# Expert steps that begin with the first quarter, and routing weights ahead of the down product

**Profiler page.** How to read it: one execution, slowest core, us unless ns; L and a number is a source line. 1 busy time by engine, 2 the same in 40 slices (tenths; PEclk the granted TensorE clock), 3 DMA queues, 4 the chain that set the end, 5 groups by cost and what they waited for, 6 DMA issues and landing times. The chain is left out here.

```text
span 495.4 us, 8395 instructions
## 1 busy us (share of the span) xinstructions
PE 394.3 (80%) x2865; PEld 311.0 (63%) x2879; DVE 374.5 (76%) x1168; ACT 207.1 (42%) x445; POOL 168.6 (34%) x277
## 2 busy tenths in 40 slices
PE   3566788888877976377349577899999999999992
PEld 1344555666655744344248466888888888888881
DVE  1587889999999732388866779678679778778775
ACT  2223557567665665275223346142223223322220
POOL 8600324223322424166422232112243333334332
PEclk9978999999999988587759978589899999999997
DMA  6910000000000000000000000000001001001001
GB/s 205 294 50 3 3 3 4 1 3 4 1 5 2 2 3 0 2 1 1 1 0 0 2 0 0 1 1 2 0 2 42 1 1 43 1 0 43 2 1 42
DMA packets 10474, 9.61 MB, mean 19 GB/s; under 512 B 1984, under 2 KB 9408, under 8 KB 10432
## 3 DMA queue, kind: packets, MB, share of 16 engines
q1 hardware_dynamic: 10432, 9.08, 6.1%
HBM read 6.79 MB, written 2.10 MB: 18 GB/s over the span
## 5 line engine op out<-in xcount | busy, mean ns | idle before, releaser
L1032 POOL TENSOR_TENSOR act_lo<-act_in,act_hi 128x256 fp32r<-128x256 f32 x72 | 51.7, 739 | 101.8 <-ACT act_hi L1124 51.9
L497 DVE TENSOR_REDUCE mx<-abank 128x2 f32<-128x512 f32 (+1 forms) x96 | 65.4, 686 | 5.5 <-PE abank L654 3.8
L335 POOL TENSOR_SCALAR_AFFINE_SELECT probs<-probs 128x1024 f32<-128x1024 f32 x32 | 35.3, 1104 | 93.5 <-ACT probs L406 93.5
L406 ACT ACTIVATE probs<-bbank 128x512 f32<-128x512 f32 x96 | 56.9, 604 | 23.8 <-PE bbank L668 23.6
L1433 PE MATMUL mm<-hT_hi,w_hi 128*128 128x512 f32 x144 | 59.2, 411 | 0.0
L1433 PE MATMUL mm<-hT_hi,w_lo 128*128 128x512 f32 x144 | 58.3, 405 | 0.0
L1433 PE MATMUL mm<-hT_lo,w_hi 128*128 128x512 f32 x144 | 58.3, 405 | 0.0
L1361 DVE SCALAR_TENSOR_TENSOR x<-dn,w,x 128x256 f32<-128x256 f32 x128 | 53.1, 477 | 1.3 <-PE dn L1433 0.9
L1342 DVE SCALAR_TENSOR_TENSOR half<-half,mm 128x512 f32<-128x512 f32 x36 | 24.6, 684 | 29.7 <-ACT half L1128 29.6
L654 PE MATMUL abank<-kT,qT 128*128 128x128 bf16 (+1 forms) x256 | 39.5, 260 | 7.7 <-DVE qT L553 5.1
L1124 ACT CAST act_hi<-act_in 128x512 fp32r<-128x512 f32 x36 | 22.3, 618 | 47.8 <-DVE act_in L1346 47.8
(11 more groups left out here) (232 smaller groups left out, 940.7 us busy)
## 6 DMA issues: line engine op xcount, KB each, us to landing
x<-in_L_attn_x SPq DMA_DIRECT2D x8, 256.0 KB, 4.2
out<-x SPq DMA_DIRECT2D x8, 256.0 KB, 2.3
w<-in_L_ffn_w_down SPq DMA_DIRECT2D x1, 1024.0 KB, 10.2
w_nat<-in_L_attn_W SPq DMA_DIRECT2D x1, 512.0 KB, 6.3
e0w<-in_L_ffn_expert_w SPq DMA_DIRECT2D x1, 256.0 KB, 5.3
qT<-nmT SPq DMA_DIRECT2D x16, 12.0 KB
e0b<-in_L_ffn_expert_b SPq DMA_DIRECT2D x1, 128.0 KB, 5.6
w<-in_L_ffn_sw_gate SPq DMA_DIRECT2D x1, 128.0 KB, 4.0
```

The costliest lines, as they stand in the source:

```text
L335: pool.affine_select(out=part, in_=part, compare_op=ALU.is_ge, fill=0.0, base=0, pattern=[[0, 8], [1, P]], channel_multiplier=-1).then_inc ...
L406: act.activation(probs[:, u, k % 6, :], bbank[n % 3][:, :], ACT.Exp, scale=SCALE).then_inc(b_exp, 1)
L497: dve.tensor_reduce(mx[:, t, par, pairs[0]:pairs[-1] + 1], abank[n % 2][:, :].rearrange("p (h s) -> p h s", h=len(pairs)), AX.X, ALU.max). ...
L1032: pool.tensor_tensor(act_lo[:, i % 2, at].bitcast(F32R), act_in[:, i % 2, at], act_hi[:, i % 2, at], ALU.subtract).then_inc(lo_ok, 1)
```

**Starting point.**

| | before |
|---|---|
| median of 3 runs | 494.44 us (492.51 to 496.15) |
| profiled execution | 497.08 us, span 495.4 us |
| PE busy | 394.3 us (80%) |
| DVE busy | 374.5 us (76%) |
| ACT busy | 207.1 us (42%) |
| POOL busy | 168.6 us (34%) |

**Task.**

```python
x = _layernorm(x + _L0_attn_ref(x, ...))
x = _layernorm(x + _L0_ffn_ref(x, ...))          # each expert takes its top 128 tokens
# L1_attn: gates, values = split(x @ W.T + b); hidden = scan(sigmoid(gates), tanh(values))
x = _layernorm(x + _L1_attn_ref(x, L1_attn_W, L1_attn_b))
# L1_ffn:
h = _rmsnorm(x, rms_weight); ht = h.reshape(-1, d)
probs = softmax(ht @ router_w)
topv, topi = top_k(probs, 2); topv = topv / sum(topv)
w_dense = zeros((t, e)); w_dense[t, topi] = topv
g = einsum('td,edf->tef', ht, w_gate); u = einsum('td,edf->tef', ht, w_up)
eo = einsum('tef,efd->ted', silu(g) * u, w_down)
moe = einsum('te,ted->td', w_dense, eo)
sh = silu(ht @ sw_gate) * (ht @ sw_up) @ sw_down
x = _layernorm(x + moe + sh)
```

**Modification.** The order of stages is written out: an `opening` up to the first quarter's router, then the expert steps at once, with the rest of the other quarters' middles `beside` them. The RMS factor is worked out from the variance (a second row of `rstd` and `shift`), so that squares and their mean are gone. The routing weights are transposed, written to DRAM, and read back as a row broadcast to all partitions (`wb`, three buffers). VectorE multiplies the up product by it (`uw`), and the product with the gate is split: the early half on VectorE, the late half on GpSimd. The nine down products of a quarter accumulate in PSUM and are added to x once. On GpSimd the low part of an expert's input moves one step later.

```diff
-ON_DVE = 3
-BEGIN = (0, 1, 3, 5)
-FIRST_EXPERT = 13
+ON_DVE = (2, 0, 2)
+WB = 3
...
+        opening = (((ADD, 0), (STAT0, 0)), ((ADD, 1), (NORM, 0), (STAT0, 1)), ((TURN, 0), (NORM, 1), (ADD, 2)),
+                   ((LIN0, 0), (STAT0, 2)), ((LIN1, 0), (Y0_LAST, 3)), ((TURN, 1), (SCAN, 0), (ADD, 3)),
+                   ((HID, 0), (LIN0, 1), (NORM, 2)), ((SCALE1, 0), (LIN1, 1), (STAT0, 3)), ((TURN1, 0), (SCAN, 1)),
+                   ((ROUTE0, 0), (NORM, 3), (ROUTE1, 0)))
+        beside = {0: ((SHARE, 0), (HID, 1)), 1: ((SCALE1, 1),), 2: ((TURN1, 1),), 3: ((ROUTE0, 1),),
+                  4: ((ROUTE1, 1),), 5: ((SHARE, 1), (TURN, 2)), 6: ((LIN0, 2),), 7: ((LIN1, 2),), 8: ((SCAN, 2),),
+                  9: ((HID, 2),), 10: ((SCALE1, 2),), 11: ((TURN1, 2),), 12: ((ROUTE0, 2),), 13: ((ROUTE1, 2),),
+                  14: ((SHARE, 2), (TURN, 3)), 15: ((LIN0, 3),), 16: ((LIN1, 3),), 17: ((SCAN, 3),), 18: ((HID, 3),),
+                  19: ((SCALE1, 3),), 20: ((TURN1, 3),), 21: ((ROUTE0, 3),), 22: ((ROUTE1, 3),), 23: ((SHARE, 3),)}
...
+            for part in opening:
+                for g, q in part:
+                    emit_stage(g, q)
+            for i in range(Q * EX + 2):
+                emit_expert(i, lambda: [emit_stage(g, q) for g, q in beside.get(i, ())])
... (SyncE)
+                if e == 0:
+                    sp.wait_ge(wrow_sb, q + 1)
+                    sp.dma_start(shares[q].rearrange("(r t) -> r t", t=P), wrow[:, q % 2, :]).then_inc(w_out, 16)
+                    sp.wait_ge(w_out, 16 * (q + 1))
+                if k >= WB:
+                    sp.wait_ge(uw_ok, routed(k - WB) + 1)
+                sp.dma_start(wb[:, k % WB, :], shares[q, e * QN:(e + 1) * QN].partition_broadcast(P)
+                             ).then_inc(wb_in[k % WB], 16)
... (GpSimd; scales(1, q) now works on two kinds, 8 values a partition)
             def expert(i, side):
-                if i < Q * EX:
-
-                    pool.wait_ge(hi_ok, i + 1)
-                    at_least(pool, dn_ps, 2 * (i - 1))
+                if 0 < i <= Q * EX:
+                    j = i - 1
+                    at_least(pool, dn_ps, 2 * (j - 1))
                     for h in range(2):
                         at = slice(h * QN // 2, (h + 1) * QN // 2)
-                        pool.tensor_tensor(act_lo[:, i % 2, at].bitcast(F32R), act_in[:, i % 2, at], act_hi[:, i % 2, at],
+                        pool.wait_ge(hi_ok, 2 * j + h + 1)
+                        pool.tensor_tensor(act_lo[:, j % 2, at].bitcast(F32R), act_in[:, j % 2, at], act_hi[:, j % 2, at],
                                            ALU.subtract).then_inc(lo_ok, 1)
+                if i < Q * EX and i % EX > 0:
+
+                    pool.wait_ge(uw_ok, i + 1)
+                    at_least(pool, lo_ok, 2 * (i - 1))
+                    pool.tensor_tensor(act_in[:, i % 2, late], half[:, i % 2, late], uw[:, i % 2, late], ALU.mult
+                                       ).then_inc(act_b, 1)
                 if i > 0 and i % EX == 0:
                     scales(2, i // EX - 1)
                 side()
... (VectorE, gated(i) for e > 0, and the sum of a quarter)
+                    dve.wait_ge(wb_in[k % WB], 16 * (k // WB + 1))
+                    dve.tensor_tensor(uw[:, i % 2, :], ub[:, :], wb[:, k % WB, :], ALU.mult).then_inc(uw_ok, 1)
+                    dve.wait_ge(uw_ok, i + 1)
+                    at_least(dve, lo_ok, 2 * (i - 1))
+                    dve.tensor_tensor(act_in[:, i % 2, early], h[:, early], uw[:, i % 2, early], ALU.mult
+                                      ).then_inc(act_ok, 1)
+            def add_down(q):
+
+                normed(dve, 1, q)
+                for b in range(2):
+                    dve.wait_ge(dn_ps, 2 * EX * (q + 1) - 1 + b)
+                    xv = x[:, QT * q + 2 * b:QT * q + 2 * b + 2, :]
+                    dve.tensor_tensor(xv, xv, dn[b][:, :].rearrange("p (n c) -> p n c", n=2), ALU.add
+                                      ).then_inc(dn_add, 1)
+                dve.wait_ge(dn_add, 2 * (q + 1))
+                statistics(2, q)
```

More of the change, by code:

```diff
@@ L792, in rest_of_layers @@
 def rest_of_layers(nc, m, out):
+    shares = nc.dram_tensor("shares", (Q, E1 * QN), F32).ap()
     with ExitStack() as ctx:
@@ L817, in rest_of_layers @@
         r1_lo = sb("r1_lo", [P, 2, E1])
[L818 to L832, removed]
         cnt = sb("cnt", [P, 3], BF16)
-        lim = sb("lim", [P, 2])
-        tot = sb("tot", [P, 5])
         gsum = sb("gsum", [P, NT])
-        hidden = sb("hidden", [P, NT, C])
-        w1T = sb("w1T", [P, 2, 2 * C])
         w1T_hi = sb("w1T_hi", [P, 2, 2 * C])
@@ L843, in rest_of_layers, with scratch @@
         b1h = sb("b1h", [P, 2])
+        with ExitStack() as search:
+            def scratch(name, shape, dt=F32):
+                return search.enter_context(nc.sbuf_tensor(name, shape, dt))
+            over = scratch("over", [P, 2, P])
+            tie = scratch("tie", [P, 2, P])
+            nth = scratch("nth", [P, 2, P])
+            upper = scratch("upper", [P, 2 * P], I32)
+            lower = scratch("lower", [P, 2 * P], I32)
+            frac = scratch("frac", [P, 2 * P])
+            fine = scratch("fine", [P, 2 * P])
+            junk = scratch("junk", [P, 2 * P], BF16)
+            above = scratch("above", [P, 2, 2 * P], BF16)
+            thr = scratch("thr", [P, 2, 4])
+            pre = scratch("pre", [P, 4])
+            met = scratch("met", [P, 3])
+            kth = scratch("kth", [P, 1])
+            cand = scratch("cand", [P, 1])
+            lim = scratch("lim", [P, 2])
+            tot = scratch("tot", [P, 5])
+            w1T = scratch("w1T", [P, 2, 2 * C])
+            prob = scratch("prob", [P, 2, P])
+        hidden = sb("hidden", [P, NT, C])
+        wb = sb("wb", [P, WB, QN])
+        uw = sb("uw", [P, 2, QN])
+        wrow = sb("wrow", [E1 * QT, 2, P])
         hid = hidden[:, :, :].rearrange("p (q n) c -> p q (n c)", q=Q).rearrange("p q (k t) -> p q k t", k=2)
@@ L854, in rest_of_layers @@
         mv = sb("mv2", [P, NT, 2])
[L855 to L859, removed]
+        den = sb("den", [P, 2, NT])
+        rstd = sb("rstd2", [P, 2, NT])
+        shift = sb("shift2", [P, 2, NT])
         xr = sb("xr", [P, QT, C])
@@ L864, in rest_of_layers @@
         top = sb("top", [P, QT, E1])
-        w1 = sb("w1", [P, NT, E1])
+        left = sb("left", [P, QT, E1])
+        w1 = sb("w1", [P, 2, E1, QT])
         half = sb("half", [P, 2, QN])
@@ L890, in rest_of_layers @@
                                                   sem("h_ps"), sem("h_add"))
-        sq_ok, ms_ok, xr_ok, xr_ps, hT_ok = sem("sq_ok"), sem("ms_ok"), sem("xr_ok"), sem("xr_ps"), sem("hT_ok")
+        xr_ok, xr_ps, hT_ok = sem("xr_ok"), sem("xr_ps"), sem("hT_ok")
+        uw_ok, act_b = sem("uw_ok"), sem("act_b")
+        wrow_ps, wrow_sb, w_out = sem("wrow_ps"), sem("wrow_sb"), sem("w_out")
+        wb_in = [sem(f"wb_in{i}") for i in range(WB)]
         lg_ps, lg_sub, lg_exp, w_ok = sem("lg1_ps"), sem("lg1_sub"), sem("lg1_exp"), sem("w_ok")
@@ L908, in row @@
             return weights[:, r % 3, r // 3].rearrange("p k f -> p (k f)")
[L912 to L923, removed]
@@ L926, in rest_of_layers @@
+        in_order = [u for part in opening for u in part] + [u for i in sorted(beside) for u in beside[i]]
+        tr_uses = [[u for u in in_order if u[0] in (TURN, HID, TURN1, (ROUTE0, SHARE)[i])] for i in range(2)]
+        tr_read = {TURN: (x2_low, 2), HID: (h_add, 2), TURN1: (hlo_ok, 2), ROUTE0: (lg_sub, 1), SHARE: (wrow_sb, 1)}
         block = ctx.enter_context(nc.Block())
         def tr_free(pe, g, q, i):
-            k = tr_uses.index((g, q))
+            k = tr_uses[i].index((g, q))
             if k == 0:
@@ L932, in tr_free @@
                 return pe.wait_ge(g_sb, 1)
[L933 to L940, removed]
-        def follow(emit_stage, emit_expert):
[L943 to L948, removed]
+            pg, pq = tr_uses[i][k - 1]
@@ L950, in normalise @@
+            read, per_quarter = tr_read[pg]
+            pe.wait_ge(read, per_quarter * pq + (i + 1 if per_quarter == 2 else 1))
+        def follow(emit_stage, emit_expert):
+            for part in opening:
[3 more added lines that the diff above has]
+                emit_expert(i, lambda: [emit_stage(g, q) for g, q in beside.get(i, ())])
         def normalise(eng, i, q, tiles):
@@ L963, in normed, with routed, store @@
         def normed(eng, i, q):
-            eng.wait_ge(ln_dve[i], ON_DVE * (q + 1))
-            eng.wait_ge(ln_act[i], (QT - ON_DVE) * (q + 1))
+            if ON_DVE[i] > 0:
+                eng.wait_ge(ln_dve[i], ON_DVE[i] * (q + 1))
+            eng.wait_ge(ln_act[i], (QT - ON_DVE[i]) * (q + 1))
+        def routed(k):
+            return k // E1 * EX + k % E1 + 1
         @block.sync
         def _(sp):
-            for q in range(Q):
+            def store(q):
                 normed(sp, 2, q)
@@ L974, in _, with share_row @@
```

(154 more changed lines are left out.)

24 lines of the change are left out of this document (7 added, 17 removed).

**Outcome.** Change in run time: +3.1%.

The changed kernel takes 510.04 us as the median of 4 runs (506.73 to 512.13), the kernel before beside it 494.47 us: a ratio of 1.031 (95% interval 1.024 to 1.038), so about 12 to 19 us slower. The profiled execution took 512.13 us, with a span of 510.4.

The account below looks back on a forecast made before the run. The prediction took TensorE to set the end behind the search. It set 26 us of stalls and low clock against 14 us won, and named 502 us, likely between 486 and 513.

Parts of the forecast that it names:

- VectorE's weighted sums: Beside the expert matmuls: the sums the change removes are hidden beside TensorE's work, so removing them gives nothing by itself.
- the first expert starts 32 us earlier: Before the first gate matmul, at 321 us in the kernel before: the first expert would start near 289 us.
- 28 us of middles: Between experts: 5 us for quarter 1 and 11.5 us for each of quarters 2 and 3, against about 8 before.
- some 12: Over the experts' stretch: the gain in us if there were no stalls, from the earlier start and the moved middles.
- 14 won: Near the end of the forecast: the us won that were set against 26 us of stalls and low clock.
- low parts come late behind the scales: On GpSimd: TensorE waits about 6 us at step 0, 5.5 each at 9 and 18, about 2 at 27.
- the low clock: TensorE's clock: 3 us lost at the start, and some 4 more as it falls in the gaps.
- The strongest way to the other side: At TensorE's waits: they overlap more than thought, TensorE loses only some 5 us, and the time is 486 us.

**Why the prediction was right in direction and short in size.**

The main cause of the 510.04 us, against 494.47 before, is one reordering on GpSimd. The down product reads its input as a high and a low part, and GpSimd subtracts the low part. The change emitted this subtraction one expert step later, behind the scales of the layer norm (its `rstd` and `shift`). GpSimd ran its instructions in the order in which they were emitted: at the end of the first quarter it stood idle for VectorE's statistics, 6.16 and 2.23 us, while the high part had been ready for 8.5 us when the subtraction began. The Trainium skill agrees: "TensorE: Matmul & The Clock Gate", in the table of specifications at its head, calls the queues of ScalarE, VectorE and GpSimd strict first-in, first-out. Moved back alone, that block took the changed kernel from 1.031 to 0.995 of the kernel before. Put alone into the kernel before, it made that kernel 1.030, which is 14.5 us. With all the rest of the change except the early start, and the low part early, the time was 1.0015.

Point by point:

- **That VectorE's weighted sums are hidden, and that removing them gains nothing: right.** VectorE's busy time fell from 374.5 to 334.2 us. The kernel with weights, DRAM and PSUM sums on the old steps, low part early, took 1.0015 (0.999 to 1.004) of the old time. This is the saving and the cost of the new way together; the two were not measured apart.
- **That the first expert starts 32 us earlier: right.** Counted from the end of the search, the first gate matmul came after 42.5 us (290.98 - 248.47) and before after 76.3 (321.03 - 244.69): 33.8 us earlier.
- **That 28 us of middles now run between experts, against 8 before: about right.** The chain shows 10.8 us for each of quarters 2 and 3 (1.00 + 5.5 + 0.87 + 0.87 + 2.57), 4.3 for quarter 1 and 0.4 for the transposes of the weights: 26.3 us. In the kernel before the timeline has two sets of transposes (0.86 and 0.79) and two of logits (2.70 and 2.94) behind the first gate matmul: 7.3 us. The gain without stalls was thus 33.8 - 19.0 = 14.8 us. The prediction first said "some 12" and two sentences later "14 won" without saying why.
- **That low parts come late behind the scales at steps 0, 9, 18 and 27 (the last three end a quarter): right, and sized well in sum.** The forecast was 6, 5.5, 5.5 and 2 us. Measured were 3.4, 7.2, 7.2 and 2.3, in sum 20.1 against 19. The first was shorter: the chain there has one sum, its statistics and one power ahead of the low part, and the weights' trip through DRAM, which the forecast counted, is not in it. The two big ones were longer: from the end of the first quarter's last down product (353.3 us) to the first half of the low part the row of two sums, two statistics and two powers took 10.7 us, not 9.
- **That the low clock takes 3 us at the start and 4 behind the gaps: the 3 us were no new cost.** The first twelve gate and up matmuls took 5.2 us in the changed kernel, not 2.8, at a granted clock of 0.50, but in the kernel before they took 5.3 at 0.50 too. Between the first gate matmul and the end of the last up matmul lie 206.1 us in the changed kernel (to 497.1) and 161.3 before (to 482.4). Without middles and waits, 159.7 and 154.0 are left, 5.7 us more where the prediction had 7. Behind the gap of 7.2 us twelve down matmuls took 2.90 us, not 1.44, at a granted clock of 0.50. The Trainium skill, "TensorE: Matmul & The Clock Gate", "Part 1: The HAM clock gate", says that the throttled state is the default and that activity releases it. The trace agrees: from 367 to 375 us, when TensorE was busy all the time, the granted clock was 0.95 again.
- **The step that failed is the last one, from the sum to the stated time.** The terms as written, 26 us lost against 14 won, give 12 us slower, or 506.5 us. The text then named 502, about 4 us less, and gave no reason. Nothing in the runs bears this out: 25.8 us were lost (20.1 of waits and 5.7 of slower matmuls) against 14.8 won, which is 11.0, and from the end of the search on the profiles differ by 11.2. The sum was right within 1 us, in part by luck, since too much for the low clock made up for too little for the waits. The measured 510.04 was 15.6 us slower, inside the range, but twice the 7.5 that the stated time implied. Of the 4.4 us between 11.2 and 15.6, the profiled execution lost 3.8 in attention, before anything that the sum covers.
- **The strongest way to the other side, TensorE losing only some 5 us: wrong for this kernel.** It describes the kernel with both orders mended: low part early and the hidden states of quarters 2 and 3 out of the step that ends a quarter. That took 489.6 us, 0.985 (0.982 to 0.988); the forecast of that case was 486.

What the early start itself is worth was measured with the low part early: 0.995 against 1.0015, about 3 us (2.1 from the end of the search on in the profiles, 248.6 against 250.7). So early a start gives so little mostly because 19 us of middles move between the experts (26.3 now, 7.3 before), and because VectorE's two sums and two statistics in one step still held the gate bank, the PSUM bank that the next gate product needs, for 3.6 us twice. Behind each of these waits twelve gate and up matmuls took about 5.3 us, not 2.75, at a granted clock of 0.50. Taken apart, they gave 5 us more. Taken apart while the low part was still late, they gave nothing (1.030), for each wait of 7.2 us became one of 3.4 and one of 2.4 or 2.9, and the matmuls between them ran at a lower clock: eight transposes took 1.72 us, not 0.87.

Two things stay open. The time at the low clock was not laid out gap by gap. And how much of the 15.6 us is the clock in attention is not known: it was 3.8 us in the profiled execution, the slowest of the four, and no trace of the other three was kept.

**What to carry to other kernels.**

When a stage is moved on an engine that works in order, ask what it now stands behind and what that waits for. Here the scales of one or two stages (1.0 and 1.64 us for the powers), each waiting for another engine, stood ahead of 0.75 us of work that TensorE needed, and one block in the wrong place cost 3%. Put what the bounding engine waits for ahead of everything that serves a later stage, and only then spread the side work; in this kernel the spreading gained nothing while the wait for the scales was there, and 5 us once it was gone. If the terms of a forecast are summed, forecast the sum.

**What the runs showed of the hardware.**

A broadcast of 2 KB from DRAM to all 128 partitions (256 KB) landed in 3.1 us in the median, 32 times in the changed kernel, and the chain that ended last holds no DMA from 270 us on. GpSimd's power took 1.01 us on 4 values a partition and 1.64 on 8, close to the 1.7 that was estimated from the earlier trace rows. GpSimd's product of 128x256 took 0.97 or 0.98 us in 25 of 28 cases from 330 us on, where it ran beside VectorE's product of the same two tiles as below, and 0.78 in the three where VectorE's had ended before. Whether the shared tiles are the reason was not tried. Gaps of one length did not all bring TensorE's clock down: of three gaps of 2.46 or 2.47 us in the kernel before with the late low part, one was followed by twelve down matmuls in 2.90 us (granted clock 0.50), the others by the same twelve in 1.7 (1.00).

In the timeline of the changed kernel:

```profile
370.98 0.42 DVE L1417 TENSOR_TENSOR act_in<-half,uw 128x256 f32<-128x256 f32 x1
371.02 0.97 POOL L1069 TENSOR_TENSOR act_in<-half,uw 128x256 f32<-128x256 f32 x1 [4.08 <-DVE uw L1414]
```
